# mLSTM attention and capacity-routed experts on one core: output sums and the running state moved to TensorE, values copied in phase 1, scores by row blocks, base rows in the tail

## What was changed

- State: instead of a 128x132 product per half that DVE masks and adds, PE writes each head's 32x33 block alone and accumulates the decayed old state onto it in PSUM, by a product with a diagonal matrix of the decay. ACT builds the diagonals (4 per batch) and copies the state out. Each state is made ahead of the chunk's own product, and so is the early output of the next chunk.
- Sums: the early output, scaled by DVE, is added to the own part by a product with the identity in PSUM. ACT copies the sum to hs, in place of the addition on DVE.
- Scores: eight products of 32 rows by 128 columns, each head on its own rows of the array, replace two of 128 rows by 512 columns. The spread copy of the queries and its 64 DMAs are gone. The score buffer holds one chunk instead of two, so the scores of a chunk wait for the decay product of the chunk before.
- All 16 value copies have a buffer of their own, and 14 are made in phase 1.
- Norms: the denominator is written into the row of sums and squared with the rest. The router takes the raw rows with centred weights, so the normalized rows of ACT before the router are gone; all pairs have two chunks.
- Base rows are made after the last own product, half by ACT and half by DVE, and stored in four large DMAs. Rows are scattered one chunk at a time. 15 expert weight buffers instead of 16; 13 experts are loaded in the loop.

```diff
-    NW = 11
-    NSLOT = 16
-    LAG = 5
-    CHOSEN = LAG + CH + 1
+    NW = 10
+    NSLOT = NW + 5
+    NU = NT // 2
+    GROUPS = [(q * CH, (q + 1) * CH) for q in range(B)]
...
-        ve = sb("ve", [P, 4, NH * H1 + CW - H1])
+        ve = sb("ve", [P, NT, NH * H1])
         vp = sb("vp", [P, 2, NH, H1])
-        carried = sb("carried", [P, NH, H1])
...
-            def spread_queries(n):
-                if n == 0:
-                    sp.wait_ge(zeros_set, 2)
-                sp.wait_ge(qk_copied, n + 1)
-                if n >= 2:
-                    sp.wait_ge(scores_done, n - 1)
-                for h in range(HG):
-                    r = slice(h * HD, (h + 1) * HD)
-                    sp.dma_start(qm[r, n % 2, :, h, :], qT[r, :, chunk(n)]).then_inc(qm_in[n % 2], 16)
-            spread_queries(0)
-            spread_queries(1)
...
+            sp.wait_ge(own_done, NT)
+            for e in range(NW + 2, NSLOT):
                 load_expert(e)
-            for n in range(NT - 7, NT):
-                if n == NT - 5:
-                    sp.wait_ge(own_done, NT)
-                    sp.wait_ge(ve_ready, NT)
-                    for e in range(NW, NSLOT):
-                        load_expert(e)
-                store_base(n)
+            for q in range(B):
+                store_base(q)
...
+                if s % 2 == 0:
+                    if s + 3 < NT:
+                        mask_m(s + 3)
+                    if s >= 9:
+                        scatter_rows(s - 9)
+                    if s >= 2:
+                        head_scale((s - 2) // 2)
+                else:
+                    if s >= 5:
+                        row_scale((s - 5) // 2)
+                    if s >= 9:
+                        scatter_rows(s - 9)
+                    if s + 3 < NT:
+                        mask_m(s + 3)
+            scatter_rows(7)
+            head_scale(NU - 1)
+            scatter_rows(8)
+            row_scale(NU - 2)
+            scatter_rows(9)
+            row_scale(NU - 1)
+            for n in range(10, NT):
+                scatter_rows(n)
...
+            def values(n):
+                if n == 0:
+                    act.wait_ge(ones_set, 1)
+                if n in LOAD_AT:
+                    act.wait_ge(c_in[LOAD_AT[n]], 16)
+                nc.scalar.copy(ve[:, n].rearrange("p (h d) -> p h d", h=NH)[:, :, 0:HD],
+                               ctxN[:, n, :].rearrange("p (h d) -> p h d", h=NH)).then_inc(ve_ready, 1)
             for n in range(NT):
                 copy_qk(n)
+                if n <= HN:
+                    values(n)
                 if n == HN + 1:
                     softplus_exp(0)
                 if n == HN + 2:
                     softplus_ln(0)
+                if n >= HN + 3:
+                    values(n - 2)
...
+            def diagonals(b):
+                act.wait_ge(chdec_ready, b // HB + 1)
+                for i in range(b * G, (b + 1) * G):
+                    for k in range(2):
+                        last = nc.scalar.activation(dg[:, 2 * i + k, :], ident, ACT.Copy, scale=chdec[:, i, k:k + 1])
+                last.then_inc(dg_ready, 1)
+            def copy_state(n):
+                k = n_state(n)
+                act.wait_ge(state_done, k)
+                if k > 2:
+                    act.wait_ge(early_done, k - 2)
+                nc.scalar.copy(state[:, k % 2].rearrange("p g w -> p (g w)"),
+                               pstate[:, 0:G * HG * H1]).then_inc(state_ready, 1)
+            def copy_outputs(n):
+                act.wait_ge(own_done, n + 1)
+                if n >= 4:
+                    act.wait_ge(norm_step, n // 2 - 1)
+                nc.scalar.copy(hs[:, n % 4].rearrange("p h d -> p (h d)"), own).then_inc(hs_ready, 1)
...
+            diagonals(0)
+            copy_state(0)
+            decay_of(0, 0, NH)
             softplus_exp(1)
+            decay_of(1, 0, NH)
+            values(NT - 2)
+            values(NT - 1)
...
                 if s == 3:
                     exp_args(1)
                 if s == 4:
                     copy_tok(1)
+                if s + 1 < NT and (s + 1) % CH < CH - 1:
+                    copy_state(s + 1)
+                if s % 2 == 0 and s >= 4:
+                    copy_x1((s - 4) // 2)
                 if s + 2 < NT:
-                    values(s + 2)
-                if s >= LAG:
-                    norm_x1(s - LAG)
-                if s >= LAG + 1:
-                    copy_logits(s - LAG - 1)
-                if s >= CHOSEN and (s - CHOSEN) % CH == 0:
-                    exp_logits((s - CHOSEN) // CH)
-                if s >= LAG:
-                    copy_x1(s - LAG)
+                    decay_of(s + 2, 0, 2)
                 if s % 2 == 0 and s >= 2:
                     squares((s - 2) // 2)
...
+                if s + 2 < NT:
+                    decay_of(s + 2, 2, NH)
+                if s == 0:
+                    softplus_ln(1)
+                copy_outputs(s)
+                if s == 1:
+                    diagonals(1)
+                if s in (5, 6):
+                    diagonals(s - 3)
+                if s in (7, 11):
+                    exp_logits((s - 7) // CH)
+            squares(NU - 1)
+            exp_logits(2)
...
             def scores(n):
-                pe.wait_ge(qm_in[n % 2], 16 * HG * (n // 2 + 1))
-                if n >= 2:
-                    pe.wait_ge(c_ready, n - 1)
+                if n == 0:
+                    pe.wait_ge(qk_copied, NT)
+                else:
+                    pe.wait_ge(c_ready, n)
                 for g in range(G):
-                    last = nc.tensor.matmul(pq[:, 2 * (n % 2) + g, :], kT[:, g, chunk(n)],
-                                            qm[:, n % 2, g].rearrange("p h i -> p (h i)"), start=True, stop=True)
+                    for t in range(HG):
+                        r = slice(t * HD, (t + 1) * HD)
+                        last = nc.tensor.matmul(pq[:, t, g * P:(g + 1) * P], kT[r, g, chunk(n)], qT[r, g, chunk(n)],
+                                                start=True, stop=True)
                 last.then_inc(scores_done, 1)
...
+            def own_outputs(n):
+                more = n % CH > 0
                 pe.wait_ge(c_ready, n + 1)
-                pe.wait_ge(ve_ready, n + 1)
                 if n == 0:
                     pe.wait_ge(gates_copied, 1)
                 else:
                     pe.wait_ge(hs_ready, n)
+                if more:
+                    pe.wait_ge(carried_ready, n_state(n - 1))
+                    nc.tensor.matmul(own, ident, carried[:, n % 2].rearrange("p h d -> p (h d)"), start=True, stop=False)
                 for h in range(NH):
                     for t in range(HG):
-                        lo = h * P + t * HD
+                        lo = (h % HG * G + h // HG) * P + t * HD
                         last = nc.tensor.matmul(pown[t * HD:(t + 1) * HD, h * H1:(h + 1) * H1],
                                                 decay[:, n % 5, lo:lo + HD],
-                                                ve[:, n % 4, h * H1:(h + 1) * H1], start=True, stop=True)
+                                                ve[:, n, h * H1:(h + 1) * H1], start=not more,
+                                                stop=not more or h == NH - 1)
                 last.then_inc(own_done, 1)
             def state_sum(n):
                 k = n_state(n)
+                b, c = divmod(n, CH)
                 pe.wait_ge(vp_ready, k)
                 if k > 1:
-                    pe.wait_ge(fresh_ready, k - 1)
+                    pe.wait_ge(state_ready, k - 1)
                 else:
-                    pe.wait_ge(tok_ready, 1)
-                w = HG * H1
-                for g in range(G):
-                    last = nc.tensor.matmul(pstate[:, g * w:(g + 1) * w], ctxN[:, n, g * P:(g + 1) * P],
-                                            vp[:, k % 2, g * HG:(g + 1) * HG, :].rearrange("p h d -> p (h d)"),
-                                            start=True, stop=True)
+                    pe.wait_ge(state_zeroed, 1)
+                if c > 0:
+                    pe.wait_ge(dg_ready, b + 1)
+                for h in range(NH):
+                    g, t = divmod(h, HG)
+                    o_ = pstate[t * HD:(t + 1) * HD, h * H1:(h + 1) * H1]
+                    last = nc.tensor.matmul(o_, ve[:, n, h * H1:h * H1 + HD], vp[:, k % 2, h, :],
+                                            start=True, stop=(c == 0))
+                    if c > 0:
+                        last = nc.tensor.matmul(o_, dg[:, 2 * (b * G + g) + c - 1, t * HD:(t + 1) * HD],
+                                                state[:, (k - 1) % 2, g, t * H1:(t + 1) * H1],
+                                                start=False, stop=True)
                 last.then_inc(state_done, 1)
...
-                    transpose_x1(s - LAG)
+                if s + 1 < NT:
+                    early_outputs(s + 1)
```

(178 more changed lines are left out.)

499 lines of the change are left out of this document (167 added, 332 removed).

## The computation

```python
# per head: log_fg = log_sigmoid(fg); cs = cumsum(log_fg) with a leading 0
log_D = where(tril, (cs - cs.T)[1:, 1:], -inf) + ig.T
max_log_D = max(log_D, axis=-1, keepdims=True)
D = exp(log_D - max_log_D)
C = (q @ (k.T / sqrt(DH))) * D
normalizer = maximum(abs(C.sum(-1, keepdims=True)), exp(-max_log_D))
h = C / (normalizer + EPS) @ v            # then an RMS norm per head
x = x + h(layernorm(x), ctx, ctx)         # q, k, v; gates are x @ igate/fgate + bias
# experts, on xt = layernorm(x)
probs = softmax(xt @ w_router); top1 = argmax(probs); gate = probs[top1]
pos = cumsum(onehot(top1))[token, top1] - 1; accepted = pos < C    # C = 80
y = (silu(buf @ w_gate) * (buf @ w_up)) @ w_down                   # per expert
x = x + (xt + where(accepted, y[slot] * gate, 0))
```

## Baseline

| | before |
|---|---|
| median of 3 timed runs | 260.3 us (259.41 to 260.31) |
| profiled execution | 259.07 us, span 257.3 us, mean granted clock 0.913 |
| busy PE / DVE / ACT / POOL | 197.8 / 171.2 / 105.6 / 126.0 us |

### Its profile

The page is one execution under the profiler, slowest core; times in us unless marked ns, Lnnn a source line. Parts: engine busy times, 40 slices in busy tenths (PEclk is TensorE's granted clock), DMA queues, the critical chain, the costliest instruction groups (busy, mean ns, idle before and its releaser), DMA issues.

```text
span 257.3 us, 7564 instructions
## 1 busy us (share of the span) xinstructions
PE 197.8 (77%) x2868; PEld 155.2 (60%) x2868; DVE 171.2 (67%) x496; ACT 105.6 (41%) x285; POOL 126.0 (49%) x129
## 2 busy tenths in 40 slices
PE   0999785861977595588487284989999999999990
PEld 0899762531645373455255163978888888888860
DVE  3675756599988897999989976025655556455540
ACT  1236558955484979394954344201010110101100
POOL 7131006125253628362468826633666766667652
PEclk9999999795699997999889755799999999999996
DMA  7970069779978898432282894477999999610010
GB/s 202 329 221 24 0 188 359 246 230 310 267 250 276 271 295 267 137 96 73 58 276 103 264 382 175 140 169 191 308 349 329 366 296 390 185 37 26 25 30 18
DMA packets 37732, 52.46 MB, mean 204 GB/s; under 512 B 6435, under 2 KB 22314, under 8 KB 37696
## 3 DMA queue, kind: packets, MB, share of 16 engines
q1 hardware_dynamic: 35392, 47.86, 59.7%
q0 software_dynamic: 2304, 4.12, 4.8%
HBM read 40.92 MB, written 9.58 MB: 196 GB/s over the span
## 4 chain that ended last, share of the span: by engine, by line
PE 47%; DVE 22%; DMA 9%; issue 5%; SPq 5%; POOL 5%; ACT 5%; POOLq 1%; DVEq 0%; ACTq 0%
PE pq L861 16%; PE pq L870 12%; DMA decay<-mrows 7%; PE pown L654 4%; POOL small L433 3%; PE pstate L879 3%; PE pq L710 2%; SPq L307 2%; DVE decay L1046 2%; PE pq L695 2%; ACT decay L539 2%; DVE st L1143 2%; DMA rowsX<-in_x_dram 2%; DVE rowsX L1139 1%; DVE hs L1135 1%
## 5 line engine op out<-in xcount | busy, mean ns | idle before, releaser
L472 POOL DMA_INDIRECT out_dram<-qkT x32 | 29.2, 912 | 28.5 <-DVE qkT L1287 27.6
L409 POOL TENSOR_SCALAR_AFFINE_SELECT decay<-decay 128x1024 f32<-128x1024 f32 x16 | 18.3, 1141 | 46.7 <-DMA decay<-mrows 46.5
L641 ACT ACTIVATE qkT<-pq 128x160 f32<-128x160 f32 x32 | 9.7, 304 | 75.6 <-PE pq L861 71.3
L539 ACT ACTIVATE decay<-decay,tok 128x128 f32<-128x128 f32 x128 | 39.0, 387 | 1.6 <-POOL decay L409 1.6
L710 PE MATMUL pq<-qm,qkT 128*128 128x512 f32 x64 | 36.2, 695 | 1.1 <-DMA qm<-qkT 1.1
L433 POOL TENSOR_TENSOR small<-small,cst 128x16 f32<-128x16 f32 (+1 forms) x9 | 24.3, 2701 | 15.1 <-DVE small L1084 15.0
L861 PE MATMUL pq<-qkT,W 128*64 128x80 f32 x704 | 29.3, 236 | 0.0
L1278 DVE TENSOR_TENSOR qkT<-pq,qkT 128x160 f32<-128x160 f32 x32 | 10.4, 325 | 25.0 <-ACT qkT L641 25.0
L861 PEld LDWEIGHTS pq<-qkT,W 128*64 128x64 f32 x704 | 25.8, 138 | 1.8
L464 POOL TENSOR_TENSOR qkT<-qkT 80x256 f32<-80x256 f32 x32 | 23.7, 740 | 5.9 <-DVE qkT L1264 5.4
L870 PE MATMUL pq<-W,qkT 128*80 128x256 f32 x88 | 24.0, 395 | 0.0
(11 more groups left out here) (154 smaller groups left out, 414.1 us busy)
## 6 DMA issues: line engine op xcount, KB each, us to landing
decay<-mrows SPq DMA_DIRECT2D x16, 512.0 KB, 5.9
W<-in_L_ffn_w_gate_dram SPq DMA_DIRECT2D x22, 256.0 KB, 3.6
W<-in_L_ffn_w_up_dram SPq DMA_DIRECT2D x22, 256.0 KB, 4.2
W<-in_L_ffn_w_down_dram SPq DMA_DIRECT2D x22, 256.0 KB, 5.4
xbuf<-xinit SPq DMA_DIRECT2D x1, 2600.0 KB, 12.7
qkT<-xbuf SPq DMA_DIRECT2D x7, 325.0 KB, 6.5
qm<-qkT SPq DMA_DIRECT2D x64, 32.0 KB, 3.8
out_dram<-base SPq DMA_DIRECT2D x16, 128.0 KB, 3.5
```

What stands on the lines that cost most here:

```text
L409: nc.gpsimd.affine_select(out=v, in_=v, compare_op=ALU.is_ge, fill=NEG, base=0, pattern=[[0, NH], [1, P]], channel_multiplier=-1).then_inc ...
L472: nc.gpsimd.indirect_dma_start(out=out_rows, out_offset=bass.IndirectOffsetOnAxis(ap=erow[0:C, d % NR, D + 3:D + 4].bitcast(U32), axis=0), ...
L539: last = nc.scalar.activation(v, v, ACT.Exp, bias=tok[:, f, c, r0 + h:r0 + h + 1])
```

## Expected

DVE was taken to bound the chunk loop before, the loop ACT to PE to ACT after. From 260.3 us, 17 less in the loop and 2 more at the start gave 245, plus 1 for DMA: 246 us, range 238 to 256.

## On the chip

The kernel now needs 3.6% less time.

| | before | after |
|---|---|---|
| median, first comparison | 260.25 us (259.41 to 260.31) | 248.95 us (247.51 to 249.63) |
| median, second comparison, another chip | 259.45 us | 247.94 us |
| span of the profiled execution | 257.3 us | 245.6 us |

The ratio is 0.9636, interval 0.9572 to 0.9700, and 0.9557 (0.9486 to 0.9628) in the second comparison; the quotients of the medians in the table are 0.957 and 0.956. Some executions are disturbed and run slower at random; they are left out of all ratios, but not of the medians.

The account below looks back on a forecast made before the run.

Parts of the forecast that it names:

- DVE bounds the loop; it loses 1.6 to 1.7 us per chunk, 26 us in all: Chunk loop: DVE, busy 9.55 of 10 us, sheds 1.6 to 1.7 of some 6.5 us per chunk, if it alone counted.
- 1.3 us per chunk: Chunk loop: DVE loses state mask and two updates in three chunks of four, hs addition in all: about 1.3 us per chunk.
- The shorter normalizer and the coefficients made once per half: Chunk loop, on DVE: these two together save an estimated 0.35 us more per chunk.
- 5.5 us per chunk, 17 us less: Chunk loop: from some 6.5 to 5.5 us per chunk, set by ACT to PE to ACT, 17 us less.
- The new limit is ACT waiting in order behind the early output and the state product of PE, 1.3 us in three chunks of four: Chunk loop: ACT stands in order behind these PE products, some 1.3 us of waiting in three chunks of four.
- ACT's work: Chunk loop: exponentials, two copies, squares, router copies and diagonals bring ACT to an estimated 4.4 us per chunk.
- One us for DMAs that meet the decay loads: Added to the sum: 1 us for DMA of weights that meets the decay loads.
- The start costs 1 to 2 us, the tail hardly gains, the experts keep their time: Around the loop: ACT starts 1 to 2 us later, tail stays about 15 us, PE-bound experts keep their time.

Follow-up runs that it names:

- before, row blocks and thinned DVE: Kernel before with scores by row blocks, no query-spreading DMAs, and state mask, updates and hs addition cut to few columns: 254.85 us, ratio 0.9800.
- before, thinned DVE alone: Kernel before with state mask, two state updates and addition into hs cut to a few columns each, same order and waits: 257.51 us, ratio 0.9738.

## Afterwards

### Why the prediction held, and where a step of it missed

The main cause of the gain is work taken off DVE in the chunk loop. From the first to the last decay product the loop went from 96.39 to 85.50 us while DVE's busy time in it fell from 85.44 to 66.78 us. Two experiments show the cause. The changed kernel with 40 DVE instructions added that compute nothing of use, and nothing else altered, took 256.49 us against 247.94 us on the same chip: 8.6 of the 11.5 us gained were gone. The changed kernel with the sum and the state put back on DVE took 254.54 us: 6.6 us were gone (5.5 us without its slowest execution), although ACT had 10.9 us less to do in the loop.

The loops of all kernels in one table:

| kernel | DVE busy, us | loop, us | DVE idle, us |
|---|---|---|---|
| before, scores by row blocks alone | 87.70 | 96.67 | 9.0 |
| after, DVE padded | 86.38 | 95.50 | 9.1 |
| before | 85.44 | 96.39 | 11.0 |
| after, sum and state on DVE | 81.58 | 91.71 | 10.1 |
| the same, in the second comparison | 81.57 | 91.60 | 10.0 |
| before, row blocks and thinned DVE | 78.28 | 91.03 | 12.8 |
| before, thinned DVE alone (a slower execution) | 76.89 | 95.95 | 19.1 |
| after, large store in phase 1 | 68.07 | 82.24 | 14.2 |
| after | 66.78 | 85.50 | 18.7 |
| after, in the second comparison | 66.34 | 85.05 | 18.7 |
| after, the queries' DMAs issued again | 65.77 | 87.18 | 21.4 |

Above some 80 us of DVE work the loop is that work plus 9 to 11 us. Below, DVE idles more, and from 81.6 to 66.3 us of work on one chip the loop gained 6.6 us for 15.2 us of work, less than half.

**"DVE bounds the loop; it loses 1.6 to 1.7 us per chunk, 26 us in all."** The limit was right, the term too large: DVE lost 18.7 us between the decay products. In the kernel before, the instructions that left had taken 16.1 us there: the state masks and updates 10.1 us, the steps into hs 6.0 us. The forecast had 1.3 us per chunk, some 20 us, mostly because it counted two updates in three chunks of four, and they ran in two of four (16 instructions, where the forecast has 24), and because two of the steps into hs fall behind the last decay product:

```profile
L1125 DVE SCALAR_TENSOR_TENSOR state<-state,chdec,fresh 128x132 f32<-128x132 f32 x16 | 5.0, 353 | 2.1 <-PE pearly L730 1.8
...
L1120 DVE TENSOR_TENSOR fresh<-pstate,cst 128x264 f32<-128x264 f32 x8 | 3.4, 424 | 0.0
```

The shorter normalizer and the coefficients made once per half saved 2.7 us, where 0.35 us per chunk is 5.6 us. And the multiplications into hs and additions into rowsX took 2.5 us more than before: three of the twelve took 1.46 to 1.56 us instead of 0.69, each while POOL masked a decay matrix.

**"5.5 us per chunk, 17 us less."** The step after was right: 88.22 us from the first decay product to the last step into hs, 5.51 us in 16 chunks. The step before was put at some 6.5 us and was 102.87 / 16 = 6.43 us, so the saving was 14.65 us, not 17.

**"The new limit is ACT waiting in order behind the early output and the state product of PE, 1.3 us in three chunks of four."** This is the step that failed: the right 5.5 us came from a wrong account, and so partly by luck. ACT's work was estimated well, 4.4 us per chunk against 63.07 us in the loop, some 4.2. But twelve such waits would be 15.6 us; ACT's state copies waited 3.6 us in four places, 1.4 us at most. The change makes the state ahead of the chunk's own product, so the copies seldom had to wait for it. ACT waited longer for the own products of PE, 9.9 us in five places before its copies of the sums. The waits of the other engines that fill the loop (engine and line that waited, for whom; us in all, times, longest; from 44 to 131 us):

```profile
PE pq L712 <- DVE decay L1059: 14.5, 6, 6.0
...
PE pown L751 <- issue: 5.9, 2, 4.1
```
```profile
DVE lwork L1188 <- PE pearly L803: 5.3, 2, 4.6
...
DVE hs L1115 <- POOL small L403: 4.4, 4, 1.4
```

The scores of a chunk wait for the decay product of the chunk before, since there is one score buffer; DVE waits for POOL's power (2.9 us a pair) and for PE's counts of the router's choices; and PE stood still for 4.12 and 1.82 us for nothing that another engine owed it. Which of these sets the 5.5 us was tested for the last alone, by moving the large store. What the single buffer costs here was not tried; in the kernel before, going to scores by row blocks with one buffer left the loop at 96.67 against 96.39 us, under 87.70 us of DVE work.

**"One us for DMAs that meet the decay loads."** Too small, and it named the weights, not the store. With the 2.6 MB store that initializes the row buffer moved to phase 1, where the DMA engines rest, the loop took 82.24 us against 85.50, and the time was 0.9315 of before against 0.9636 and 0.9557 for the changed kernel. So 3.3 us of loop were lost to this meeting of transfers, some of it in the two stalls of PE. The forecast did not see that the change itself moved the store there: the kernel before issued it at 54.32 us and had no such stall, the changed kernel at 75.14 us. They lie inside the 5.5 us per chunk: without them the chunk would have taken an estimated 5.3 us, 3.3 of 88.22 us less.

**"The start costs 1 to 2 us, the tail hardly gains, the experts keep their time."** The first decay product came 1.06 us later. From the last step into hs to the last slot the tail went from 14.94 to 16.90 us, 2.0 us longer. Its chain before and after:

```profile
145.20 1.63 POOL small L433
...
148.60 0.34 DVE hs L1135
...
155.94 0.20 ACT logits L578
```
```profile
135.44 0.70 DVE small L1089
...
139.20 0.70 DVE hs L1115
...
144.52 0.22 ACT logits L569
```

From the last step into hs to the last multiplication by the norm it took 3.95 us before and 8.14 us after. The power of the last pair took 2.58 us, but it started only at 136.59 us, 5.5 us after the sum was there: in DVE's order the placement of the third batch's rows, until 135.42 us, stands ahead of the last pair's norm. From there to the logits the pair saved 2.0 us, 5.32 us against 7.34 for two single chunks. No run tried another order. From the last slot to the end both kernels took 97.6 to 97.7 us.

So the sum came near by terms that offset each other: the loop gained 14.65 us instead of 17, the start cost 1.06 us instead of 2, the tail grew by 1.96 us instead of 0, and the 1 us for transfers is inside the loop as measured. Together 11.7 us of span, where 14 us of time were forecast.

The rival causes are small. Scores by row blocks alone, with the 64 DMAs that spread the queries gone, gave 0.6%. Issuing these DMAs again in the changed kernel left it at 252.41 against 261.16 us, a quotient of 0.967, with two of four executions at 247.9 and 250.66 us. Some 4.9 to 6.0 us of the gain remain with sum and state on DVE (254.54 or 253.43 us against 259.45): row blocks are 0.6% of the time, 1.6 us, and the rest, shorter norms, the router on raw rows and base rows in the tail, was not taken apart.

Three results stay open. The kernel before with DVE thinned alone gave 0.9738, with row blocks added 0.9800: their intervals overlap, and both gained less than was expected of DVE's work alone. The profiled loop of the first, 95.95 us with 76.89 us of DVE, fits the table badly, but it is from one of its two slower executions. And the chain of waits through the loop of the kernel before passes two decay loads, of 5.93 us at 67.57 and 6.68 us at 89.94, while the chain through the changed loop passes none; what that is worth beside DVE's work no run shows.

### What to carry to other kernels

Cost a move between engines by the busy time of the limiting engine in that stage and by its idle time there: here the loop was DVE's work plus about 10 us while DVE had over some 80 us of work, and less than half of each us saved showed between 81.6 and 66.3 us. Where the limit goes next is read from who would wait last, and not from which engine received the work: ACT, which got the new state copies, waited 3.6 us for them and not 15.6. Put large transfers without a deadline where the DMA engines rest: in the loop the 2.6 MB store cost 3.3 us, with later decay loads and two stalls of PE. And read each engine's fixed order at the end of the loop: by the traces, work for an earlier batch in front of the last pair's norm cost more here than the longer power did.

### What was not expected of the hardware

**PE stops amid a group of products.** In both profiles of the changed kernel PE halted at the same place, with 54 of the 64 records of a group behind it, for 4.12 and 5.20 us. With the queries' DMAs issued again it halted there for 4.37 us, and with DVE padded for 1.49 us. The mean DMA share around it was over 1:

```profile
80.00:90.00 10.00, 6.72 (x178) 5.03 (x179) 8.19 (x23) 7.49 (x25) 3.56 (x2) 0.83 1.09 247
```

With the large store gone from the stretch the halt was gone too, and the share was 0.85. The page counts an "instruction" queue of 27 packets and 0.44 MB beside the kernel's own. The Trainium skill, "Runtime: NRT & Kernel Launch", section "Instruction fetch mechanics", says that each engine's sequencer fetches its instructions in 16 KiB blocks through a DMA queue of its own. The trace agrees, as 0.44 MB in 27 packets is 16 KB each. That the fetch came late because of the store is an inference: the halt and the store went together, but no row shows the fetch itself late.

**A DVE instruction with both inputs in SBUF is stretched while POOL works.** In the kernel after:

```profile
76.69 0.69 DVE L1115 TENSOR_TENSOR hs<-hs,small 128x512 f32<-128x512 f32 x1 [1.19 <-POOL small L403]
77.28 1.09 POOL L377 TENSOR_SCALAR_AFFINE_SELECT decay<-decay 128x1024 f32<-128x1024 f32 x1
77.42 1.50 DVE L1119 TENSOR_TENSOR rowsX<-rowsX,hs 128x512 f32<-128x512 f32 x1
```

L1119 takes 0.69 us alone and 1.50 us beside the mask; an instruction of 16 columns with both inputs from hs, started with two masks at 104.41 us, took 2.12 us instead of 0.18. The decay product, which reads PSUM and SBUF, stayed between 1.21 and 1.23 us in all 16 chunks. The Trainium skill, "SBUF — State Buffer", section "SBUF: two separate sides", describes a pair of ports that DVE, with two SBUF inputs, and GpSimd hold in turn for a whole instruction. The durations of L1119 agree.

**Scores by row blocks come with a lower granted clock.** With scores by row blocks alone, and so with one score buffer, the clock of the loop fell from 0.89 to 0.71 at the same loop length. In the changed kernel it is 0.76 and 0.81 in the two profiles. Parts of that loop run at the lower level of 1.2 GHz: two records of the identity product took 1.18 us in the chain at 80.97 us, where the granted clock was 0.50, and 0.64 us at 85.57 us, where it was 1.00. Whether the narrow products or PE's waits for the single buffer lower the clock, and what the clock adds to the loop now that DVE idles in it, no run separates.
